# GpSimd multiplies row shares by column exponentials for two of four key heads of a product-key layer

## The chip, the cores and the metric

The kernel runs on one core of a Trainium2 chip. The metric is the device time of one execution in microseconds. A core has TensorE (PE, matmuls), VectorE (DVE), ScalarE (ACT), GpSimd (POOL) and SyncE (SP), which run on their own and meet at semaphores.

## The reference, cut to what matters

Two decoder layers over x of 2 x 1024 rows of 256: gated cross-attention to 154 context rows, then a gated feed-forward part. The change is in the feed-forward part of the first layer, a product-key expert layer with four heads:

```python
sim = einsum('pbthn,hkpn->pbthk', q, keys)          # 64 keys each for p = x, y
sx, ix = top_k(sim[0], 8);  sy, iy = top_k(sim[1], 8)
scores, pk = top_k(sx[..., :, None] + sy[..., None, :], 8)   # 8 of 64 pairs
w = silu(einsum('btd,bthkd->bthk', hidden, down_embed[indices]) * softmax(scores))
experts = einsum('bthk,bthkd->btd', w, up_embed[indices])
```

There are 1024 experts, index 64 ix + iy, so only 16 rows ix reach one of their own; the rest go to the last expert. Beside it stands a dense path with silu. The second layer then has an additive attention (a tanh of feature plus context row, for each of 154 context rows) and a mixture of 8 experts of which 2 are taken.

## The kernel before, in words

The 2048 rows are 16 tiles of 128 rows, one row of x to a partition. All is float32. After a short setup a "front" runs over the tiles i = 0 to 15 and overlaps several stages: attention of tile i+2, norms of tiles i+1 and i+3, the key layer of tile i, search of the best keys of tile i+1. Every engine has its program in one order written out by hand (`front_plain` for tiles 0 to 3, `front_tanh` for tiles 4 to 15), and each step waits on a semaphore of its producer. From tile 4 on, each front tile is fused with one round of 78 tanh rows of the second layer (ScalarE, L671, `tanh_rows`, a ring of 13 rows that TensorE consumes in L1739). These rounds need the features of a whole group of four tiles, so the first tile of a group (4, 8, 12) starts on ScalarE only when the last tile of the group before has been written (L1137). Tiles 14 and 15 have no attention steps left. After the front the routing and the expert tiles follow (L1937, L1957).

The key layer is dense: for each row of the tile VectorE makes a 4 x 16 x 64 array `b4` (in `big1`, 4096 words of a partition). `ffn_picked` (L1068) writes 1 where a pair is among the best eight. `ffn_columns` waits for the exponentials of ScalarE (`ffn_exp`, L630, into `e_in`) and multiplies by the column exponentials (L1073, 4096 elements). `ffn_gated` sums the softmax denominators (L1076), takes reciprocals (L1077), scales the row exponentials to row shares (L1079) and those for the last expert (L1080), and multiplies `b4` by the row shares (L1081, 4096 elements); three small steps for the last expert follow (L1083 to L1086). Then come `ffn_weigh_last` (L1090), `ffn_weigh` (L1094, products with TensorE's result), silu and sums (L1101 to L1121).

Around these stand, in VectorE's order: `att_shift` (L932 row maxima from PSUM, L935 subtraction, PSUM scores less row maxima), in plain tiles one of its two calls in front of `ffn_picked` and one behind it, in tanh tiles one between `ffn_picked` and `ffn_columns` and one in front of `ffn_gated`. `ffn_up` (L1013) and a norm stand between `ffn_columns` and the second shift in tanh tiles. GpSimd does only 1-element steps in the front: the inverse roots of the norms (L514 to L528).

`ffn_link` puts a semaphore wait of VectorE on its own instruction behind it.

Of the kernel before, what the change touches and what calls it, by code (L numbers as in the profile page):

```python
# [7 lines left out]
ALU = mybir.AluOpType  # L8
# [5 lines left out]
AX = mybir.AxisListType  # L14

P = 128
# [11 lines left out]
PH, NK = 4, 64  # L28
NE = 1024
NX = NE // NK  # L30
# [29 lines left out]
def build(nc, t, out):  # L60

    ctx = ExitStack()
    with ctx:
# [11 lines left out]
        def sem(name):  # L75
            return ctx.enter_context(nc.semaphore(name))
# [119 lines left out]
        big2 = words(PH * NE)  # L196
        up_act = big2[:, 0:FF]
        up_t = big2[:, FF:2 * FF]

        w1 = [words(DC * FF, front0 + k * DC * FF) for k in range(2)]  # L200
        w2 = words(E * FC * D, front0 + E * DC * FF)
# [101 lines left out]
        sims_read = sem("sims_read")  # L303
        e_in_ready = sem("e_in_ready")
        e_done = sem("e_done")
        g_made = sem("g_made")
        down_made = sem("down_made")
        u_ready = sem("u_ready")
# [57 lines left out]
        CONSTS = 8  # L366
        TABLES = 11
        A_STEPS = 4
        F_STEPS = 20
        N_STEPS = 2  # L370
        G_STEPS = 1

# [123 lines left out]
        def _(pool):  # L496
# [15 lines left out]
            def rstd_a(i):  # L512
                pool.wait_ge(a_var_ready, i + 1)
                nc.gpsimd.tensor_tensor(a_var, a_stat[:, 1:2], eps, ALU.add).then_inc(a_eps_added, 1)  # L514
                pool.wait_ge(a_eps_added, i + 1)
                nc.gpsimd.tensor_tensor(a_rstd, a_var, neg_half[:, 0:1], ALU.pow).then_inc(a_rstd_ready, 1)
# [7 lines left out]
            def rstd_n(i):  # L524
                pool.wait_ge(n_var_ready, i + 1)
                nc.gpsimd.tensor_tensor(n_var, n_stat[:, 1:2], eps, ALU.add).then_inc(n_eps_added, 1)
                pool.wait_ge(n_eps_added, i + 1)
                nc.gpsimd.tensor_tensor(n_rstd, n_var, neg_half[:, 0:1], ALU.pow).then_inc(n_rstd_ready, 1)  # L528

            def front_plain(i):  # L530
                j, m = i + 1, i + 3
                rstd_f(j)
                rstd_a(m)
                rstd_n(i)

            def front_tanh(i, one=True, three=True):
                j, m = i + 1, i + 3
                if one:
                    rstd_f(j)
                if three:  # L540
                    rstd_a(m)
                rstd_n(i)
# [51 lines left out]
        def _(act):  # L594
# [33 lines left out]
            def ffn_exp(i):  # L628
                act.wait_ge(e_in_ready, i + 1)
                nc.scalar.activation(e_in[:, :, :], e_in[:, :, :], ACT.Exp).then_inc(e_done, 1)  # L630
# [42 lines left out]
            def front_plain(i):  # L673
                j, l = i + 1, i + 2
                ffn_up_silu(i)
                att_exp(l, 0)
                ffn_exp(i)
                att_exp(l, 1)
                att_prob_t(l, 0)
                att_prob_t(l, 1)  # L680
                att_prob_t(l, 2)
                att_prob_t(l, 3)
                att_prob_t(l, 4)
                ffn_last_silu(i)
# [109 lines left out]
        def _(dve):  # L794
# [271 lines left out]
            def ffn_picked(i):  # L1066

                ffn_link(i, 11, nc.vector.tensor_tensor(b4, sc[:, PH:2 * PH, :].unsqueeze(2).broadcast_to([P, PH, NX, NK]),  # L1068
                                                        t16_.unsqueeze(3).broadcast_to([P, PH, NX, NK]), ALU.is_ge))

            def ffn_columns(i):
                dve.wait_ge(e_done, i + 1)
                nc.vector.tensor_tensor(b4, b4, e_in[:, :, 16:80].unsqueeze(2).broadcast_to([P, PH, NX, NK]), ALU.mult)  # L1073

            def ffn_gated(i):
                ffn_link(i, 12, nc.vector.tensor_reduce(den4, e_in[:, :, 80:88], AX.X, ALU.add))  # L1076
                ffn_link(i, 13, nc.vector.reciprocal(den4, den4))  # L1077
                d4 = den4.unsqueeze(2)
                nc.vector.tensor_tensor(e_in[:, :, 0:16], e_in[:, :, 0:16], d4.broadcast_to([P, PH, 16]), ALU.mult)  # L1079
                ffn_link(i, 14, nc.vector.tensor_tensor(e_in[:, :, 88:96], e_in[:, :, 88:96], d4.broadcast_to([P, PH, 8]), ALU.mult))  # L1080
                nc.vector.tensor_tensor(b4, b4, e_in[:, :, 0:16].unsqueeze(3).broadcast_to([P, PH, NX, NK]), ALU.mult)  # L1081

                ffn_link(i, 15, nc.vector.tensor_tensor(e_in[:, :, 88:96], e_in[:, :, 88:96], far_off.rearrange("p (h i) -> p h i", h=PH), ALU.mult))  # L1083
                ffn_link(i, 16, nc.vector.tensor_tensor(gb4, grid_sel.rearrange("p (h i j) -> p h i j", h=PH, i=8),
                                                        e_in[:, :, 88:96].unsqueeze(3).broadcast_to([P, PH, 8, 8]), ALU.mult))
                ffn_link(i, 17, nc.vector.tensor_tensor(gb4, gb4, e_in[:, :, 96:104].unsqueeze(2).broadcast_to([P, PH, 8, 8]), ALU.mult))  # L1086

            def ffn_weigh_last(i):
                dve.wait_ge(g_made, i + 1)
# [7 lines left out]
            def ffn_silu(i, k):  # L1097

                if k == 2:
                    dve.wait_ge(u_tanh, i * 3 + 1)  # L1100
                    nc.vector.scalar_tensor_tensor(grid, grid_rep, 1.0, grid_b, ALU.add, ALU.mult, accum_out=last_sum)  # L1101
                else:
                    dve.wait_ge(u_tanh, i * 3 + k + 2)
                    h = slice(k * 2 * NE, (k + 1) * 2 * NE)
                    v = nc.vector.scalar_tensor_tensor(big1[:, h], big2[:, h], 1.0, big1[:, h], ALU.add, ALU.mult)  # L1105
                    if k == 1:
                        ffn_link(i, 18, v)

            def ffn_last_sum(i):
                dve.wait_ge(u_tanh, i * 3 + 1)  # L1110
                ffn_link(i, 18, nc.vector.tensor_reduce(last_sum, grid_rep, AX.X, ALU.add))

            def ffn_sum(i, k, native=False):

                if k == 0 and native:
                    dve.wait_ge(u_tanh, i * 3 + 3)
                if k == 0:
                    ffn_link(i, 19, nc.vector.tensor_tensor(big1[:, 0:2 * NE], big1[:, 0:2 * NE], big1[:, 2 * NE:4 * NE], ALU.add))  # L1118
                else:
                    ffn_link(i, 20, nc.vector.tensor_tensor(big1[:, 0:NE], big1[:, 0:NE], big1[:, NE:2 * NE], ALU.add))  # L1120
                    nc.vector.tensor_scalar(big1[:, NE - 1:NE], big1[:, NE - 1:NE], last_sum, None, ALU.add).then_inc(w_ready, 1)  # L1121

            def ffn_w_t(i, k):
# [21 lines left out]
            def front_plain(i, u):  # L1145
                j, l, m = i + 1, i + 2, i + 3
                ffn_norm(j)
                att_norm(m)
                att_shift(l, 0)
                ffn_xn(j)  # L1150
                ffn_picked(i)
                att_shift(l, 1)
                ffn_columns(i)
                ffn_gated(i)
                ffn_weigh_last(i)
                ffn_weigh(i, 0)
                ffn_weigh(i, 1)
                att_scale(l)
                ffn_xn_t(j)
                ffn_last_sum(i)  # L1160
                att_xn(m)
                att_att_t(l)
                ffn_sum(i, 0, True)
                ffn_sum(i, 1)
                att_add(l)
                ffn_best(j)
                ffn_grid(j)
                ffn_shift(j)
                ffn_limits(j)
                ffn_add(i, True)  # L1170
                att_xn_t(m)
                last_norm(i)
                ffn_row_hits(j)
                last_xn(i)
                att_q(m)
                last_xn_t(i)
                ffn_row_limits(j)
                ffn_row_least(j)
                ffn_feat(i, u)

            def front_tanh(i, u, tanh, one, two, three):
                j, l, m = i + 1, i + 2, i + 3
                ffn_picked(i)
                if two:
                    att_shift(l, 0)
                ffn_columns(i)
# [889 lines left out]
```

## Time and profile before

| what | us |
|---|---|
| median of 3 runs | 1485.23 (1481.97 to 1487.43) |
| the profiled execution's own time | 1480.0 |
| its span, first to last instruction | 1478.2 |
| VectorE busy | 1006.4 (68%) |
| ScalarE busy | 1033.7 (70%) |
| TensorE busy | 1227.6 (83%), a modelled figure |
| GpSimd busy | 141.8 (10%) |

Shares of busy time are averages over stages; what bounds the front and what bounds the rest are different things. Idle time of an engine that nobody waits for costs nothing.

### The profile page before, as it was taken

What the parts mean: (1) busy time and instruction counts of PE and PEld (TensorE: products, weight loads), DVE (VectorE), ACT (ScalarE), POOL (GpSimd) and SP (SyncE); (2) the same over time, 40 slices, a digit from 0 to 9 for tenths busy, and PEclk for the clock granted to TensorE, in tenths of its full rate; (3) what the DMA queues carried; (4) which work ended last, traced back from release to release, by engine and by line L of the source; (5) the groups of instructions that cost most, each with busy time, mean ns of one, the idle gap of its engine ahead of it and who ended that gap; (6) DMA issues with size and microseconds to landing.
All of it is one profiled execution on the core that took longest, in us unless ns stands there. A gap on an engine that the chain in (4) does not pass through costs nothing.

```text
span 1478.2 us, 25560 instructions
## 1 busy us (share of the span) xinstructions
PE 1227.6 (83%) x8562; PEld 774.2 (52%) x8562; DVE 1006.4 (68%) x2379; ACT 1033.7 (70%) x1750; POOL 141.8 (10%) x186
## 2 busy tenths in 40 slices
PE   5577877788888889888888888776678989889997
PEld 2356655544444445454454544331235557789996
DVE  3578999879999979999998998866541103511211
ACT  0222433399999979999979999998898996223331
POOL 1000000000000000000000000000230111322222
PEclk9578889789999989999998999987779999999999
DMA  6960000000000000000000000007224334465562
GB/s 210 347 213 1 0 0 0 0 1 4 1 4 4 0 12 1 2 2 0 2 0 12 4 1 3 3 1 283 89 80 124 107 94 133 148 183 175 175 181 65
DMA packets 49507, 98.40 MB, mean 67 GB/s; under 512 B 6920, under 2 KB 39304, under 8 KB 42760
## 3 DMA queue, kind: packets, MB, share of 16 engines
q1 hardware_dynamic: 40680, 88.17, 17.5%
q0 software_dynamic: 7152, 8.53, 3.3%
q8 instruction: 51, 0.84, 0.2%
q10 hardware_dynamic: 1584, 0.53, 0.2%
q14 instruction: 40, 0.33, 0.1%
HBM read 67.74 MB, written 30.28 MB: 66 GB/s over the span
## 4 chain that ended last, share of the span: by engine, by line
DVE 34%; PE 29%; ACT 19%; issue 12%; POOL 2%; DMA 1%; DVEq 0%; ACTq 0%; SPq 0%; POOLq 0%
ACT arena L671 16%; PE pa L1937 7%; PE pf L1957 7%; DVE arena L1068 3%; PE pr L1739 3%; DVE arena L1073 3%; DVE arena L932 3%; DVE arena L1094 2%; DVE arena L1105 2%; PE pf L1725 2%; DVE arena L1118 2%; PE pa L1678 2%; DVE arena L935 1%; PE pf L1684 1%; DVE arena L1021 1%
## 5 line engine op out<-in xcount | busy, mean ns | idle before, releaser
L671 ACT ACTIVATE arena<-arena 128x512 f32<-128x512 f32 x1248 | 775.6, 715 | 45.3 <-DVE arena L1137 23.9
L1739 PE MATMUL pr<-arena 128*32 128x512 f32 x2496 | 352.9, 653 | 70.3 <-ACT arena L671 65.5
L1739 PEld LDWEIGHTS pr<-arena 128*32 128x32 f32 x2496 | 64.0, 113 | 245.7 <-ACT arena L671 174.4
L755 ACT ACTIVATE arena<-pa,arena 128x128 f32<-128x128 f32 x312 | 87.8, 377 | 138.2 <-PE pa L1937 137.7
L1937 PE MATMUL pa<-arena 128*128 128x128 f32 x1248 | 150.2, 279 | 11.4 <-ACT arena L755 8.8
L1937 PEld LDWEIGHTS pa<-arena 128*128 128x128 f32 x1248 | 147.7, 195 | 22.3 <-issue 17.6
L1957 PE MATMUL pf<-arena 128*128 x624 | 144.1, 383 | 0.6 <-issue 0.6
L1957 PEld LDWEIGHTS pf<-arena 128*128 128x128 f32 x624 | 116.4, 191 | 23.3 <-issue 7.7
L1478 DVE TENSOR_SCALAR arena<-arena 128x1 int32<-128x1 f32 x39 | 6.0, 154 | 149.5 <-PE pf L1924 149.5
L1492 DVE TENSOR_TENSOR arena<-pf,arena 128x256 f32<-128x256 f32 x39 | 16.6, 425 | 126.1 <-PE pf L1957 118.8
L577 POOL DMA_INDIRECT out<-arena x39 | 60.8, 1560 | 279.3 <-DVE arena L1494 262.7
L609 ACT ACTIVATE arena<-arena 128x1232 f32<-128x1232 f32 x32 | 39.1, 1223 | 52.9 <-DVE arena L935 52.9
L1684 PEld LDWEIGHTS pf<-arena 128*128 128x128 f32 x512 | 67.2, 215 | 14.3 <-issue 13.9
L1094 DVE TENSOR_TENSOR arena<-arena,pf 128x2048 f32<-128x2048 f32 x32 | 72.5, 2280 | 0.0
L1081 DVE TENSOR_TENSOR arena<-arena 128x4096 f32<-128x4096 f32 x16 | 70.8, 4425 | 0.6
L1073 DVE TENSOR_TENSOR arena<-arena 128x4096 f32<-128x4096 f32 x16 | 70.7, 4416 | 0.1
L1068 DVE TENSOR_TENSOR arena<-arena 128x4096 f32<-128x4096 f32 x16 | 70.7, 4417 | 0.0
L1684 PE MATMUL pf<-arena 128*128 128x128 f32 x512 | 69.3, 299 | 0.0
L1697 PE MATMUL pf<-arena 128*128 128x512 f32 x128 | 58.9, 602 | 1.3 <-DVE arena L1013 1.3
L1717 PE MATMUL pf<-arena 128*128 128x256 f32 x256 | 59.6, 379 | 0.0
L1702 PE MATMUL pf<-arena 128*128 128x256 f32 x256 | 58.8, 381 | 0.0
L1105 DVE SCALAR_TENSOR_TENSOR arena<-arena 128x2048 f32<-128x2048 f32 x24 | 53.8, 2285 | 3.4 <-ACT arena L641 3.4
(274 smaller groups left out, 1758.5 us busy)
## 6 DMA issues: line engine op xcount, KB each, us to landing
arena<-in_w SPq DMA_DIRECT2D x47, 1024.0 KB, 13.0
rows_d<-arena SPq DMA_DIRECT2D x1, 17028.0 KB, 61.1
arena<-rows_d SPq DMA_DIRECT2D x39, 132.0 KB, 4.1
arena<-in_x SPq DMA_DIRECT2D x2, 1024.0 KB, 12.3
rho_d<-arena SPq DMA_DIRECT2D x64, 20.0 KB
arena<-rho_d SPq DMA_DIRECT2D x4, 320.0 KB, 3.1
arena<-in_mask SPq DMA_DIRECT2D x2, 616.0 KB, 9.8
arena<-in_w_up_t SPq DMA_DIRECT2D x1, 1024.0 KB, 9.8
```

Source lines behind the costliest of these rows:

```text
L577: pool.indirect_dma_start(out=sum_d, out_offset=bass.IndirectOffsetOnAxis(ap=token, axis=0), in_=row_out[m % 2], in_offset=None, compute_o ...
L671: nc.scalar.activation(ring[:, k % RING, :], feat_t[:, u, c, :], ACT.Tanh, bias=col).then_inc(h_ready, 1)
L755: v = nc.scalar.activation(hid_t[m % 2][:, n], hid_acc[:, n], ACT.Gelu_apprx_tanh, bias=bias_up[:, bass.ds(e * FC + f, 1)])
L1068: ffn_link(i, 11, nc.vector.tensor_tensor(b4, sc[:, PH:2 * PH, :].unsqueeze(2).broadcast_to([P, PH, NX, NK]), t16_.unsqueeze(3).broadcast_ ...
L1073: nc.vector.tensor_tensor(b4, b4, e_in[:, :, 16:80].unsqueeze(2).broadcast_to([P, PH, NX, NK]), ALU.mult)
L1081: nc.vector.tensor_tensor(b4, b4, e_in[:, :, 0:16].unsqueeze(3).broadcast_to([P, PH, NX, NK]), ALU.mult)
L1094: nc.vector.tensor_tensor(bh, bh, pf_flat[:, 0:NE].unsqueeze(1).broadcast_to([P, 2, NE]), ALU.mult).then_inc(u_ready, 1)
L1105: v = nc.vector.scalar_tensor_tensor(big1[:, h], big2[:, h], 1.0, big1[:, h], ALU.add, ALU.mult)
L1684: v = mm(pf_flat[:, f * P:(f + 1) * P], w_up[:, k, f * P:(f + 1) * P], f_xn_t[:, k, :], start=k == 0, stop=k == 1)
L1739: v = mm(pr[32 * j:32 * j + 32, :], window[:, c, 31 - r:63 - r], ring[:, kk % RING, :], start=r == 0 and c == 0, stop=last)
L1937: v = mm(hid_acc[:, f * P:(f + 1) * P], w1[m % 2][:, k * FF + f * P:k * FF + (f + 1) * P], row_t[:, k * P:(k + 1) * P], start=k == 0, stop ...
L1957: v = mm(y_acc[m % 2], hid_t[m % 2][:, f * P:(f + 1) * P], w2[:, bass.ds((e * FC + f) * D, D)], start=f == 0, stop=f == FC - 1)
```

## The change

For key heads 2 and 3 GpSimd makes one array of 2 x 16 x 64 words, row share times column exponential (`share_product`), in an unused half of `big2`. VectorE multiplies `b4` of these heads by that array once; for heads 0 and 1 it goes on with two products, of 2048 elements each. The denominators and row shares are made in a step of their own (`ffn_shares`), ahead of an `att_shift`, and it is this step that now waits for ScalarE's exponentials. In plain tiles ScalarE makes those ahead of `att_exp(l, 0)` instead of behind it. GpSimd has the new step in its order: in plain tiles behind `rstd_a(m)`, in tanh tiles first.

```diff
+        product = big2[:, 2 * NE:4 * NE].rearrange("p (h x y) -> p h x y", h=2, x=NX)
@@ gpsimd
+            def share_product(i):
+                pool.wait_ge(row_share_ready, i + 1)
+                nc.gpsimd.tensor_tensor(product, e_in[:, 2:4, 16:80].unsqueeze(2).broadcast_to([P, 2, NX, NK]),
+                                        e_in[:, 2:4, 0:16].unsqueeze(3).broadcast_to([P, 2, NX, NK]), ALU.mult).then_inc(product_ready, 1)
+
             def front_plain(i):
                 j, m = i + 1, i + 3
                 rstd_f(j)
                 rstd_a(m)
+                share_product(i)
                 rstd_n(i)
 
             def front_tanh(i, one=True, three=True):
                 j, m = i + 1, i + 3
+                share_product(i)
                 if one:
                     rstd_f(j)
@@ scalar, front_plain
                 ffn_up_silu(i)
+                ffn_exp(i)
                 att_exp(l, 0)
-                ffn_exp(i)
                 att_exp(l, 1)
@@ vector
             def ffn_columns(i):
+                ffn_link(i, 15, nc.vector.tensor_tensor(b4[:, 0:2], b4[:, 0:2],
+                                                        e_in[:, 0:2, 16:80].unsqueeze(2).broadcast_to([P, 2, NX, NK]), ALU.mult))
+
+            def ffn_shares(i):
                 dve.wait_ge(e_done, i + 1)
-                nc.vector.tensor_tensor(b4, b4, e_in[:, :, 16:80].unsqueeze(2).broadcast_to([P, PH, NX, NK]), ALU.mult)
-
-            def ffn_gated(i):
                 ffn_link(i, 12, nc.vector.tensor_reduce(den4, e_in[:, :, 80:88], AX.X, ALU.add))
                 ffn_link(i, 13, nc.vector.reciprocal(den4, den4))
                 d4 = den4.unsqueeze(2)
-                nc.vector.tensor_tensor(e_in[:, :, 0:16], e_in[:, :, 0:16], d4.broadcast_to([P, PH, 16]), ALU.mult)
+                nc.vector.tensor_tensor(e_in[:, :, 0:16], e_in[:, :, 0:16], d4.broadcast_to([P, PH, 16]), ALU.mult).then_inc(row_share_ready, 1)
                 ffn_link(i, 14, nc.vector.tensor_tensor(e_in[:, :, 88:96], e_in[:, :, 88:96], d4.broadcast_to([P, PH, 8]), ALU.mult))
-                nc.vector.tensor_tensor(b4, b4, e_in[:, :, 0:16].unsqueeze(3).broadcast_to([P, PH, NX, NK]), ALU.mult)
+
+            def ffn_gated(i):
+                nc.vector.tensor_tensor(b4[:, 0:2], b4[:, 0:2], e_in[:, 0:2, 0:16].unsqueeze(3).broadcast_to([P, 2, NX, NK]), ALU.mult)
+                dve.wait_ge(product_ready, i + 1)
+                nc.vector.tensor_tensor(b4[:, 2:4], b4[:, 2:4], product, ALU.mult)
@@ vector, front_plain
                 ffn_picked(i)
+                ffn_shares(i)
                 att_shift(l, 1)
                 ffn_columns(i)
                 ffn_gated(i)
@@ vector, front_tanh
                 ffn_picked(i)
+                ffn_shares(i)
                 if two:
                     att_shift(l, 0)
                 ffn_columns(i)
```

The later links are renumbered by one, F_STEPS goes from 20 to 21.

## Rows read from the trace of the kernel before

**Rows 1.** The page, part 4: who holds the chain that ended last.
```profile
DVE 34%; PE 29%; ACT 19%; issue 12%; POOL 2%; DMA 1%; DVEq 0%; ACTq 0%; SPq 0%; POOLq 0%
```

**Rows 2.** Stretch, its us; busy PE, PEld, DVE, ACT, POOL; clock, DMA share, GB/s.
```profile
98.42:292.49 194.07, 148.26 (x959) 112.25 (x961) 175.88 (x379) 67.10 (x75) 8.95 (x20) 0.84 0.00 0
292.49:1004.00 711.51, 610.53 (x4528) 320.84 (x4520) 640.12 (x1225) 663.21 (x1017) 28.32 (x64) 0.95 0.01 3
1004.00:1478.00 474.00, 409.50 (x2714) 302.03 (x2714) 143.26 (x594) 288.22 (x638) 96.19 (x74) 0.92 0.46 143
...
415.92:474.71 58.79, 51.13 (x400) 27.48 (x398) 56.39 (x112) 55.93 (x86) 2.63 (x6) 0.99 0.01 3
...
533.40:599.50 66.10, 55.75 (x415) 30.36 (x414) 57.65 (x113) 63.70 (x99) 2.63 (x6) 0.94 0.03 7
```

**Rows 3.** DVE in order of time, tile 1 (plain): start, us, instruction.
```profile
148.03 4.42 DVE L1068 TENSOR_TENSOR arena<-arena 128x4096 f32<-128x4096 f32 x1
152.57 1.44 DVE L932 TENSOR_REDUCE arena<-pa 128x8 f32<-128x1232 f32 x1
154.05 1.50 DVE L935 TENSOR_TENSOR arena<-pa,arena 128x1024 f32<-128x1024 f32 x2
155.47 4.42 DVE L1073 TENSOR_TENSOR arena<-arena 128x4096 f32<-128x4096 f32 x1
159.81 0.18 DVE L1076 TENSOR_REDUCE arena<-arena 128x4 f32<-128x32 f32 x1
...
160.23 0.23 DVE L1079 TENSOR_TENSOR arena<-arena 128x64 f32<-128x64 f32 x1
...
160.59 4.42 DVE L1081 TENSOR_TENSOR arena<-arena 128x4096 f32<-128x4096 f32 x1
...
166.35 4.48 DVE L1094 TENSOR_TENSOR arena<-arena,pf 128x2048 f32<-128x2048 f32 x2
170.75 0.25 DVE L955 RECIPROCAL arena<-pa 128x16 f32<-128x16 f32 x1
```

**Rows 4.** ACT, then PE, in order of time, tile 1.
```profile
152.38 0.53 ACT L630 ACTIVATE arena<-arena 128x416 f32<-128x416 f32 x1
```
```profile
168.27 0.60 PE L1645 MATMUL pa<-arena 128*128 128x128 f32 x4
```

**Rows 5.** ACT, then DVE, in order of time, tile 6: the last expert's tanh.
```profile
439.66 0.42 ACT L634 ACTIVATE arena<-arena 128x256 f32<-128x256 f32 x1 [1.25 <-DVE arena L1090]
```
```profile
440.46 0.42 DVE L1101 SCALAR_TENSOR_TENSOR arena<-arena 128x256 f32<-128x256 f32 x1
```

**Rows 6.** Waits of DVE in 292 to 1004, then timeline rows of tiles 4, 14, 15.
```profile
DVE arena L1013 <- ACT arena L613: 18.2, 5, 6.0
```
```profile
321.81 0.69 DVE L946 COPY arena<-pa 104x512 f32<-104x512 f32 x1 [0.64 <-PE pa L1624]
```
```profile
920.16 0.43 DVE L1101 SCALAR_TENSOR_TENSOR arena<-arena 128x256 f32<-128x256 f32 x1 [2.70 <-ACT arena L634]
...
974.09 0.43 DVE L1101 SCALAR_TENSOR_TENSOR arena<-arena 128x256 f32<-128x256 f32 x1 [3.55 <-ACT arena L634]
```

**Rows 7.** POOL by line (min/median/max ns), then DVE and POOL in order of time.
```profile
L528 POOL TENSOR_TENSOR arena<-arena x16: 550/962/966, 137.2 to 1000.3; 128x1 f32<-128x1 f32 x16
```
```profile
L522 POOL TENSOR_TENSOR arena<-arena x16: 548/551/602, 58.5 to 911.0; 128x1 f32<-128x1 f32 x16
```
```profile
188.17 0.68 DVE L1057 TENSOR_TENSOR arena<-arena 128x512 f32<-128x512 f32 x1
```
```profile
188.30 0.96 POOL L528 TENSOR_TENSOR arena<-arena 128x1 f32<-128x1 f32 x1
```
```profile
1000.32 0.55 POOL L528 TENSOR_TENSOR arena<-arena 128x1 f32<-128x1 f32 x1
```

**Rows 8.** Groups of POOL by line: busy us, mean ns of one, idle before.
```profile
L499 POOL MEMSET arena<- 128x1024 f32 x1 | 1.0, 957 | 0.0
...
L505 POOL MEMSET arena<- 128x256 f32 x1 | 0.3, 304 | 0.0
```

More of the change, by code:

```diff
@@ L305, in build @@
         e_done = sem("e_done")
+        row_share_ready = sem("row_share_ready")
+        product_ready = sem("product_ready")
         g_made = sem("g_made")
@@ L368, in build @@
         A_STEPS = 4
-        F_STEPS = 20
+        F_STEPS = 21
         N_STEPS = 2
@@ L1078, in ffn_gated @@
                 d4 = den4.unsqueeze(2)
-                nc.vector.tensor_tensor(e_in[:, :, 0:16], e_in[:, :, 0:16], d4.broadcast_to([P, PH, 16]), ALU.mult)
+                nc.vector.tensor_tensor(e_in[:, :, 0:16], e_in[:, :, 0:16], d4.broadcast_to([P, PH, 16]), ALU.mult).then_inc(row_share_ready, 1)
                 ffn_link(i, 14, nc.vector.tensor_tensor(e_in[:, :, 88:96], e_in[:, :, 88:96], d4.broadcast_to([P, PH, 8]), ALU.mult))
-                nc.vector.tensor_tensor(b4, b4, e_in[:, :, 0:16].unsqueeze(3).broadcast_to([P, PH, NX, NK]), ALU.mult)
-                ffn_link(i, 15, nc.vector.tensor_tensor(e_in[:, :, 88:96], e_in[:, :, 88:96], far_off.rearrange("p (h i) -> p h i", h=PH), ALU.mult))
-                ffn_link(i, 16, nc.vector.tensor_tensor(gb4, grid_sel.rearrange("p (h i j) -> p h i j", h=PH, i=8),
+            def ffn_gated(i):
+                nc.vector.tensor_tensor(b4[:, 0:2], b4[:, 0:2], e_in[:, 0:2, 0:16].unsqueeze(3).broadcast_to([P, 2, NX, NK]), ALU.mult)
+                dve.wait_ge(product_ready, i + 1)
+                nc.vector.tensor_tensor(b4[:, 2:4], b4[:, 2:4], product, ALU.mult)
+                ffn_link(i, 16, nc.vector.tensor_tensor(e_in[:, :, 88:96], e_in[:, :, 88:96], far_off.rearrange("p (h i) -> p h i", h=PH), ALU.mult))
+                ffn_link(i, 17, nc.vector.tensor_tensor(gb4, grid_sel.rearrange("p (h i j) -> p h i j", h=PH, i=8),
                                                         e_in[:, :, 88:96].unsqueeze(3).broadcast_to([P, PH, 8, 8]), ALU.mult))
-                ffn_link(i, 17, nc.vector.tensor_tensor(gb4, gb4, e_in[:, :, 96:104].unsqueeze(2).broadcast_to([P, PH, 8, 8]), ALU.mult))
+                ffn_link(i, 18, nc.vector.tensor_tensor(gb4, gb4, e_in[:, :, 96:104].unsqueeze(2).broadcast_to([P, PH, 8, 8]), ALU.mult))
             def ffn_weigh_last(i):
@@ L1106, in ffn_silu @@
                     if k == 1:
-                        ffn_link(i, 18, v)
+                        ffn_link(i, 19, v)
             def ffn_last_sum(i):
                 dve.wait_ge(u_tanh, i * 3 + 1)
-                ffn_link(i, 18, nc.vector.tensor_reduce(last_sum, grid_rep, AX.X, ALU.add))
+                ffn_link(i, 19, nc.vector.tensor_reduce(last_sum, grid_rep, AX.X, ALU.add))
             def ffn_sum(i, k, native=False):
@@ L1117, in ffn_sum @@
                 if k == 0:
-                    ffn_link(i, 19, nc.vector.tensor_tensor(big1[:, 0:2 * NE], big1[:, 0:2 * NE], big1[:, 2 * NE:4 * NE], ALU.add))
+                    ffn_link(i, 20, nc.vector.tensor_tensor(big1[:, 0:2 * NE], big1[:, 0:2 * NE], big1[:, 2 * NE:4 * NE], ALU.add))
                 else:
-                    ffn_link(i, 20, nc.vector.tensor_tensor(big1[:, 0:NE], big1[:, 0:NE], big1[:, NE:2 * NE], ALU.add))
+                    ffn_link(i, 21, nc.vector.tensor_tensor(big1[:, 0:NE], big1[:, 0:NE], big1[:, NE:2 * NE], ALU.add))
                     nc.vector.tensor_scalar(big1[:, NE - 1:NE], big1[:, NE - 1:NE], last_sum, None, ALU.add).then_inc(w_ready, 1)
```

## The prediction

> **What bounds the kernel now.** I read the chain that ended last first: VectorE holds the largest part of it, 34%, so a cheaper VectorE can pay [rows 1]. The busy table by stretch says where. In the four plain tiles VectorE is busy 175.9 of 194.1 us and ScalarE only 67.1: VectorE is the bound. In an inner tanh tile VectorE is busy 56.4 of 58.8 us and ScalarE 55.9: VectorE sets the pace, and ScalarE has some 2.9 us of air. In the first tile of a group (4, 8, 12) the tile takes 66.1 us, ScalarE is busy 63.7 of it and VectorE 57.7: ScalarE is the bound. Behind 1004 us VectorE works 143 of 474 us, and nothing is changed there [rows 2]. So VectorE sets the pace in eleven tiles, 0 to 3, 5 to 7, 9 to 11 and 13, and only what one of these gives is worth anything. Tiles 14 and 15 go by ScalarE, whose tanh VectorE waits for at L1101 [rows 6].
>
> **What goes and what comes on VectorE.** Removed are L1073 and L1081, 4096 elements each. From the start of L1073 to that of L1076 pass 4.34 us, and L1081 has the same length [rows 3]: 8.69 us together. Added are three products of 2048 elements. L1094, two of that size back to back, takes 166.35 to 170.75, that is 2.20 each [rows 3]: 6.60 us. One more wait of VectorE on its own instruction stands behind the new columns product; I estimate it at 0.12 (an end that the next instruction otherwise overlaps: 4.42 long against 4.34 from start to start, and a little for the semaphore) [rows 3]. The gain is S = 8.69 - 6.60 - 0.12 = 1.97 us a tile. The share steps (L1076 to L1080, 0.78 us from 159.81 to 160.59) only move. They now wait for ScalarE's exponentials (L630). In tile 1 these began at 152.38, just at the end of L1068 (152.45) [rows 3, 4]; one place further ahead on ScalarE they come an attention exponential earlier, under L1068, and in tanh tiles they are ordered ahead of most of the round's rows. That costs nothing; without the cover of L1068 it would be their own 0.53 us [rows 4].
>
> **GpSimd's product, T.** The trace has no large GpSimd product. Its memsets of 1024 and 256 elements take 957 and 304 ns, so 0.85 ns an element and 0.09 fixed [rows 8]: 1.83 us for one pass over 2048 elements. A product reads two operands and writes one. With all three passes side by side T is 1.83, with both reads after each other and the write beside them 3.57, with all three after each other 5.31. I take the middle of the last two, T = 4.44.
>
> The Trainium skill (GPSIMD Engine Reference, Performance versus the Vector engine) gives 4497 ns for a GpSimd add of 2048 float32 elements against 2293 on VectorE; the trace agrees on the VectorE side (2.28 us as the last of L1094's pair [rows 3]). By 4.50 the sum below would be 4.6 instead of 5.3 us.
>
> **Does it hide?** GpSimd starts when L1079 is done. Counted from the start of L1076: L1079 ends at 0.65 (160.23 + 0.23 - 159.81), I add 0.08 for the semaphore, so 0.73. Behind the share steps (0.78) comes an `att_shift` in both orders, 2.90 us from the start of L932 to that of L1073 [rows 3], so the columns product is due at 3.68. GpSimd alone, T = 4.44, would be done at 5.17, well ahead of the first use of its array (3.68 + 2.32 + 2.20 = 8.20). By the semaphores it hides, with 3 us to spare.
>
> But the two engines get in each other's way. L528 and L522 are the same operation on one element. L522 takes 551 ns, L528 takes 962; the one L528 of 550 is that of the last tile, at 1000.32. In the others, L1057 of VectorE, a product with both inputs in SBUF, started at 188.17 and ran to 188.85, and L528 started at 188.30 and ended at 189.26; in the last tile no L1057 runs [rows 7]. So GpSimd's read stands still while VectorE reads two SBUF inputs. L522, beside a reduction out of PSUM, is not touched. I take it that it holds the other way round too: while GpSimd's product runs, the columns product, two inputs in SBUF, can't start. L932 and L935 read their large operand from PSUM and go through. Then the columns product starts at 5.17 instead of 3.68: B = 0.73 + T - 3.68 = T - 2.95 = 1.49 us of new idle time, in VectorE, with all of the rest of its tile queued behind.
>
> The Trainium skill (SBUF — State Buffer, Who interferes with whom) has the rule: a VectorE instruction with two SBUF inputs and a GpSimd instruction that reads SBUF exclude each other for the whole instruction, and the one that starts first wins. By that rule, the gain is what is forecast here; without it, it is rival 1.
>
> **The sum.** Net gain a tile is S - B = 1.97 - 1.49 = 0.48 us, in general 4.92 - T. Over eleven tiles 5.3 us. New waits: in plain tiles the attention chain starts 0.78 later, since its shift does. TensorE's L1645 ends at 168.87 in tile 1, then at 169.65, and VectorE's L955 (170.75) then comes at 170.27: still no wait [rows 3, 4]. In inner tanh tiles ScalarE waits 1.25 us for L1090; that shrinks to 0.8 and nothing more [rows 5]. The first tiles of a group give nothing: VectorE waits there up to 6.0 us for ScalarE at L1013, which swallows B, and what gated saves behind it (0.78 + 4.35 - 4.40 = 0.73) only lengthens the wait of 0.64 at L946 for ScalarE's exponentials [rows 6]. In tiles 14 and 15 no shift covers GpSimd, so the columns product ends at 0.73 + 4.44 + 2.32 = 7.49 instead of 4.34, 3.15 later, of which gated gives 0.73 back; the 2.4 left are inside the waits of 2.70 and 3.55 at L1101 [rows 6]. The inverse roots queued behind the product on GpSimd (L520, L514) have inputs that VectorE makes later than 5.17 in tanh tiles, and in plain tiles they stand ahead of it. No DMA is moved. So the profiled 1480.0 goes to 1474.7, and the median of 1485.2, 5.2 above it, to about 1480.
>
> **Rivals.**
> 1. *No blocking of VectorE* (only GpSimd stands still, or VectorE reads on), or T under 2.95. For it: the rows show only GpSimd waiting. Then S = 1.97 counts, but other chains come up. In tile 6 L1090 would be done 1.97 earlier, ScalarE's L634 only 1.25 earlier, and L1101, which has little but L984 and a copy between, waits about 0.4: 1.57 in each of seven tanh tiles, 11.0. In plain tiles 1 and 2 L955 would come at 168.8 and wait until 169.65, 1.1 each; tiles 0 and 3 give 1.9 each: 5.9. Together 16.9 us: 1468. Chance 0.20.
> 2. *GpSimd slower than three passes* (its inner operand is a broadcast of one word over 64, the other one over rows). The place is the columns product; the gain is gone from T = 4.92 and measurably negative from 5.6. With four passes, T = 7.05: 11 x 2.13 = 23 us slower, 1509. Nothing in the trace speaks for it but that no such operation is in it. Chance 0.12.
> 3. *L935 is blocked as well*: its row maxima are in SBUF. It is due at 0.78 + 1.48 = 2.26 and would start at 5.17: 2.91 lost, net -0.94 a tile, 10.3 us slower, 1496. Against it: only one of its inputs is in SBUF. No GpSimd step overlaps an L935 in the rows. Chance 0.13.
> 4. *Something else moves*, TensorE's clock or an order, of either sign and a few us: 0.05.
>
> **How the numbers follow.** The forecast has 0.50. Its own range is that of T: 3.57 gives 1.35 a tile, capped at 1.1 in two plain tiles, 14.3 us, 1471; 5.31 gives -0.39, 4.3 us slower, 1489.5. All cases but rival 2 lie between 1467 and 1496, and I take that as the range. About 0.5% (7.4 us) can be told from no change. In the forecast that needs T under 4.25, a third of its chance: faster 0.16 + 0.20 = 0.36. Slower: rival 3 and most of rival 2, 0.23. The rest, 0.41, is within 0.5%.
>
> **What would show it.** In the profile after: L1079's successor on GpSimd, 128x2048, of 3.6 to 5.3 us (T). VectorE idle or stretched by T - 2.95 ahead of or inside the columns product, and nothing ahead of L935 (B, against rivals 1 and 3). VectorE busy less by about 2 us a tile. Plain tiles of about 50.6 instead of 51.1 us, inner tanh tiles of 58.3 instead of 58.8, group-first tiles unchanged at 66. No wait at the second product of gated. It is wrong if T is outside these bounds, if the blocked instruction is another one, or if the product starts so late that it meets the gated product instead.

## The result and the profile after

The changed kernel takes 1466.1 us (median of 4 runs, 1465.4 to 1466.9) against 1484.1 of the kernel before (1482.0 to 1487.4): a ratio of 0.9879, 95% interval 0.9863 to 0.9895, 18.0 us faster. Forecast were 5.3 us and a range down to 1467. The two profiled executions are 1480.0 and 1465.4, 14.6 us apart. The kernel before scatters more: the execution profiled before was one of its shorter ones.

The page, part 4, of the changed kernel, beside [rows 1]:

```profile
PE 34%; DVE 30%; ACT 22%; issue 9%; POOL 2%; DMA 1%; ACTq 1%; DVEq 0%; SPq 0%; POOLq 0%
```

VectorE has lost the first place in the chain to TensorE. The busy table of the changed kernel: plain tiles, all of the front behind them, tile 6 (columns as in [rows 2]):

```profile
98.11:282.60 184.49, 139.38 (x959) 104.53 (x962) 169.48 (x384) 67.00 (x75) 23.56 (x24) 0.88 0.00 0
282.60:990.30 707.70, 612.90 (x4528) 321.98 (x4520) 628.29 (x1237) 662.91 (x1017) 76.10 (x76) 0.95 0.01 3
407.40:465.97 58.57, 51.94 (x410) 28.00 (x406) 55.06 (x113) 55.31 (x86) 6.30 (x7) 0.99 0.01 3
```

Against [rows 2], the four plain tiles got 9.6 us shorter and all that follows in the front only 3.8 (711.5 to 707.7), though each tile had the same work taken from it. VectorE's busy time in plain tiles fell by 6.4; TensorE's granted clock rose there from 0.84 to 0.88.

Tile 1 on VectorE, in order of time, beside [rows 3]; L1078 is the old L1068:

```profile
145.72 4.42 DVE L1078 TENSOR_TENSOR arena<-arena 128x4096 f32<-128x4096 f32 x1
150.18 0.19 DVE L1087 TENSOR_REDUCE arena<-arena 128x4 f32<-128x32 f32 x1
...
150.61 0.22 DVE L1090 TENSOR_TENSOR arena<-arena 128x64 f32<-128x64 f32 x1
...
152.53 1.51 DVE L945 TENSOR_TENSOR arena<-pa,arena 128x1024 f32<-128x1024 f32 x2
153.96 2.75 DVE L1082 TENSOR_TENSOR arena<-arena 128x2048 f32<-128x2048 f32 x1
156.74 2.29 DVE L1094 TENSOR_TENSOR arena<-arena 128x2048 f32<-128x2048 f32 x1
158.95 2.28 DVE L1096 TENSOR_TENSOR arena<-arena 128x2048 f32<-128x2048 f32 x1
...
162.29 0.36 DVE L1105 TENSOR_SCALAR arena<-arena,pf 128x256 f32<-128x256 f32 x1
```

And GpSimd in the same tile:

```profile
150.91 3.65 POOL L535 TENSOR_TENSOR arena<-arena 128x2048 f32<-128x2048 f32 x1 [7.56 <-DVE arena L1090]
```

The reader is to see three things. GpSimd starts 0.73 behind the start of the share steps (150.91 - 150.18), as forecast, and takes 3.65 us, not 4.44. L942 and L945, which read PSUM, run through GpSimd's product at their old lengths. The columns product L1082, due at 153.96 while GpSimd reads until 154.56, shows as 2.75 us, where its median is 2.28 without a GpSimd product (e2 below): it is held 0.47, inside its own row, with no idle time ahead of it. The second and third product are not held. From L1078 to L1105 pass 16.57 us, where the same piece took 18.05 before (L1068 at 148.03 [rows 3] to the old L1090 at 166.08): 1.48 us of VectorE's time a tile.

### The profile page after: what moved, and what is told of

Same layout as the page of the kernel before. It is cut to its first block, busy times and chain, and to the rows that moved or that the text cites. A ratio compares the mean times of both kernels' runs of the same rounds, so it can differ in the third digit from the quotient of the medians.

```text
span 1463.6 us, 25616 instructions
## 1 busy us (share of the span) xinstructions
PE 1221.3 (83%) x8562; PEld 768.9 (53%) x8562; DVE 988.1 (68%) x2395; ACT 1033.4 (71%) x1750; POOL 204.2 (14%) x202
## 4 chain that ended last, share of the span: by engine, by line
PE 34%; DVE 30%; ACT 22%; issue 9%; POOL 2%; DMA 1%; ACTq 1%; DVEq 0%; SPq 0%; POOLq 0%
ACT arena L681 18%; PE pa L1954 8%; PE pf L1974 7%; PE pr L1756 5%; PE pf L1701 2%; DVE arena L1120 2%; DVE arena L1133 2%; DVE arena L1078 2%; PE pf L1742 2%; DVE arena L942 2%; PE pf L1719 2%; DVE arena L1109 2%; PE pa L1645 1%; DVE arena L1082 1%; DVE arena L1135 1%
## 5 line engine op out<-in xcount | busy, mean ns | idle before, releaser
L535 POOL TENSOR_TENSOR arena<-arena 128x2048 f32<-128x2048 f32 x16 | 58.5, 3657 | 148.2 <-DVE arena L1090 148.2
L1701 PEld LDWEIGHTS pf<-arena 128*128 128x128 f32 x512 | 65.9, 211 | 14.6 <-issue 14.2
L1078 DVE TENSOR_TENSOR arena<-arena 128x4096 f32<-128x4096 f32 x16 | 70.6, 4415 | 0.0
L1120 DVE SCALAR_TENSOR_TENSOR arena<-arena 128x2048 f32<-128x2048 f32 x24 | 53.8, 2284 | 3.4 <-ACT arena L651 3.4
L942 DVE TENSOR_REDUCE arena<-pa 128x8 f32<-128x1232 f32 x32 | 46.0, 1438 | 10.5 <-PE pa L1630 9.0
```

What stands on the lines that cost most here:

```text
L942: att_link(i, g + 1, nc.vector.tensor_reduce(row_max.rearrange("p (k j) -> p k j", k=4), sc, AX.X, ALU.max))
L1701: v = mm(pf_flat[:, f * P:(f + 1) * P], w_up[:, k, f * P:(f + 1) * P], f_xn_t[:, k, :], start=k == 0, stop=k == 1)
```

## The experiments

Each kernel was timed against the kernel before. Times are medians, and intervals are 95% ones of the ratio.

**Order alone, no GpSimd product, GpSimd writing, dense operands.** Four kernels on the changed one. The first has both full products back and none on GpSimd; `ffn_columns` and `ffn_gated` multiply all four heads again, and `ffn_shares` stays in its new place. The others (arguments shortened to `...`):

```diff
 e2, share_product and ffn_gated
-                pool.wait_ge(row_share_ready, i + 1)
-                nc.gpsimd.tensor_tensor(product, ...).then_inc(product_ready, 1)
+                pass
-                dve.wait_ge(product_ready, i + 1)
-                nc.vector.tensor_tensor(b4[:, 2:4], b4[:, 2:4], product, ALU.mult)
+                nc.vector.tensor_tensor(b4[:, 2:4], b4[:, 2:4], b4[:, 2:4], ALU.mult)
 e3, share_product
-                nc.gpsimd.tensor_tensor(product, ...).then_inc(product_ready, 1)
+                nc.gpsimd.tensor_tensor(row_match[:, 0:1], neg_half[:, 0:1], neg_half[:, 0:1], ALU.mult)
+                nc.gpsimd.memset(arena[:, 52064:53200].bitcast(BF16), 0.001)
+                nc.gpsimd.memset(big2[:, 2 * NE:4 * NE], 0.001).then_inc(product_ready, 1)
 e4, share_product
-                nc.gpsimd.tensor_tensor(product, ...).then_inc(product_ready, 1)
+                nc.gpsimd.tensor_tensor(big2[:, 2 * NE:4 * NE], de[:, :, :].rearrange("p c n -> p (c n)"),
+                                        ue[:, :, :].rearrange("p c n -> p (c n)"), ALU.mult).then_inc(product_ready, 1)
```

> The order alone: shares and ScalarE's exponentials early as in the changed kernel, but VectorE does both full products of 4096 elements and GpSimd makes no product. Theory (the gain is VectorE work taken away): no gain; one wait on its own instruction more in each of eleven tiles, 0.12 x 11 = 1.3 us slower than before, within 0.2% of it. Rival (the new order itself helps, since plain tiles gained up to 3.8 us where the product accounts for 1.5): at least 4 us faster than before.

Measured: 1483.8 against 1484.0, ratio 0.9991 (0.9969 to 1.0013). The order by itself gives nothing that can be measured: the medians differ by 0.3 us, and the interval ends at 4.6 us faster, a quarter of the gain.

> VectorE's instructions as in the changed kernel (three products of 2048 elements), but GpSimd makes no product; the last of the three multiplies the heads' own array by itself, so the row and column factors of heads 2 and 3 are left out. Theory (VectorE is held until GpSimd's read ends): the columns product falls from 2.75 to 2.28 us in covered tiles and from 5.75 to 2.28 in tiles 14 and 15; 0.47 x 11 = 5.2 us faster than the changed kernel, about 1461. Rival (VectorE is no longer the bound at this point, ScalarE and TensorE take over): the same time as the changed kernel within 2 us.

Measured: 1466.2, ratio 0.9867 (0.9825 to 0.9909). The hold is gone, as the theory had it, and the time is that of the changed kernel, as the rival had it: the hold of 0.47 us a tile costs nothing that can be measured. The stretches say the same: plain tiles 184.0 us against 184.5, tiles 4 to 12 545.3 against 544.8. Without the hold VectorE waits 1.0 us in the plain tiles for the attention's output, a wait that the changed kernel doesn't show.

> GpSimd writes about as long as the product took (a tiny product, a memset of 2272 bf16 and one of 2048 float32, 3.6 to 4 us by 0.85 ns an element), but reads nothing; VectorE multiplies heads 2 and 3 by that constant, so their row and column factors are left out. Theory (it is GpSimd's reading that excludes a VectorE product of two SBUF inputs): the columns product takes 2.28 us everywhere, in tiles 14 and 15 too, and the time is that of the kernel without a GpSimd product. Rival (any GpSimd work on SBUF does it): 2.7 or more in covered tiles, 5 or more in tiles 14 and 15, time as in the changed kernel.

Measured: 1467.1, ratio 0.9870 (0.9829 to 0.9911). GpSimd was busy 1.99 + 1.81 us with its memsets and held nobody.

> GpSimd's product takes two dense arrays of 2048 words (weights) instead of the two broadcast views; the factors of heads 2 and 3 are left out. Theory (time per element is two reads after each other, whatever the view): 3.66 us again and the time of the changed kernel. Rival (the broadcast of one word over 64 saves reads; a dense product takes 4.5 us, as the Trainium skill, GPSIMD Engine Reference, Performance versus the Vector engine, has it for an add): the columns product is held 0.84 us longer, 3.6 us, and the kernel is 0.84 x 11 = 9 us slower than the changed one.

Measured: 1475.8, ratio 0.9916 (0.9885 to 0.9947), slower than the changed kernel by 9.7 us between the medians and by 5.5 by the two ratios. The rival holds in the length and in the hold, and about in the price. The lines of the two instructions (min/median/max in ns), first of the changed kernel, GpSimd then VectorE:

```profile
L535 POOL TENSOR_TENSOR arena<-arena x16: 3650/3657/3668, 103.5 to 943.8; 128x2048 f32<-128x2048 f32 x16
```
```profile
L1082 DVE TENSOR_TENSOR arena<-arena x16: 2739/2754/5751, 106.6 to 943.9; 128x2048 f32<-128x2048 f32 x16
```

With dense operands:

```profile
L535 POOL TENSOR_TENSOR arena<-arena x16: 4503/4550/4577, 104.3 to 955.1; 128x2048 f32<-128x2048 f32 x16
```
```profile
L1082 DVE TENSOR_TENSOR arena<-arena x16: 3609/3658/6644, 107.3 to 955.1; 128x2048 f32<-128x2048 f32 x16
```

And VectorE's columns product beside memsets, where GpSimd only writes:

```profile
L1083 DVE TENSOR_TENSOR arena<-arena x16: 2280/2282/2294, 107.5 to 945.0; 128x2048 f32<-128x2048 f32 x16
```

GpSimd takes 4.55 us for a dense product and 3.66 for the one of the change, in which one operand is one word repeated 64 times and the other is 64 words repeated over 16 rows; which of the two saves the time these runs don't separate. The hold follows one for one: GpSimd +0.89, the columns product +0.90 in its median. The largest values are those of tiles 14 and 15, where no shift lies between; there nearly all of GpSimd's time is hold (5.75 - 2.28 = 3.47 of 3.66). With memsets the largest value is 2.29. So it is GpSimd's reading that excludes a VectorE product of two SBUF inputs, and it excludes it until it is done.

The Trainium skill (SBUF — State Buffer, Who interferes with whom) has this rule, also that a GpSimd instruction that only writes doesn't contend; these runs agree, with 2.28 us for VectorE's columns product beside memsets, 2.75 beside the change's product and 3.66 beside the dense one. Its 4497 ns for a dense add (GPSIMD Engine Reference, Performance versus the Vector engine) agrees with 4.55 here.

Of the 11.9 us between the two profiles 7.5 lie in the plain tiles (192.0 against 184.5), more than 4 x 0.90: there VectorE also waits again for the output projection and for the key scores, two waits that the section on TensorE's clock takes up:

```profile
DVE arena L976 <- PE pa L1675: 2.1, 2, 1.4
...
DVE arena L1027 <- PE pa L1707: 1.0, 1, 1.0
```

**One part alone.** e5 keeps the old functions in tanh tiles, e6 in plain ones (with the wait counts of the shares and the product less by four):

```diff
 e5, vector, front_tanh (and share_product taken out of GpSimd's front_tanh)
                 ffn_picked(i)
-                ffn_shares(i)
 ...
-                ffn_columns(i)
+                old_columns(i)
 ...
-                ffn_gated(i)
+                old_gated(i)
 e6: the same in front_plain, and ffn_exp(i) behind att_exp(l, 0) again
```

> The change in tiles 0 to 3 alone; tiles 4 to 15 keep both full products and the old place of the shares. Theory (in plain tiles VectorE's work less its hold is 1.5 us a tile, and TensorE at its lower clock held VectorE for 3.7 us more in the four tiles of the kernel before, which goes with it): the stretch of plain tiles 9 to 10 us shorter than in the profile before, the rest as before: about 10 of the 18 us of the whole change, 1474. Rival (the gain is spread as the sum has it, four of eleven tiles): 6 us, 1478.

> The change in tiles 4 to 15 alone; tiles 0 to 3 as before. Theory (ScalarE, which waited 1.1 to 1.3 us a tile for L1090, becomes the bound, and tile 14 gets longer): 4 us, up to 8 if TensorE's clock falls kindly, 1476 to 1480. Rival (seven tiles by 1.5 us): 10.5 us, 1473.5.

Measured: plain tiles alone 1473.7, ratio 0.9919 (0.9892 to 0.9945), 10 us faster, with 185.1 us from tile 0 to tile 4 against 194.1. Tanh tiles alone 1479.4 against 1483.6, ratio 0.9982 (0.9959 to 1.0005): 4 us by the medians, 3 by the ratio, and by its interval not apart from nothing. Four plain tiles gave more than half of the whole; both theories hold. The plain tiles of e6 are those of the kernel before, so its profile is a second look at them: 197.4 us against 194.1, with longer waits of VectorE for the output projection and for the key scores (us in total, times, longest; in the profile before they were 2.6 and 1.1):

```profile
DVE arena L975 <- PE pa L1689: 4.3, 4, 1.6
...
DVE arena L1026 <- PE pa L1721: 2.1, 3, 1.0
```

**Less work for VectorE still.** e11 is e2 without its last product, 2.2 us less a tile again:

```diff
-                dve.wait_ge(product_ready, i + 1)
-                nc.vector.tensor_tensor(b4[:, 2:4], b4[:, 2:4], product, ALU.mult)
```

> The changed kernel without GpSimd's product and without the third product of VectorE, so that heads 2 and 3 go without their row and column factors: 2.2 + 0.47 us less on VectorE a tile. Theory (in tanh tiles ScalarE is the bound since the change): the stretch from tile 4 to tile 13 stays within 2 us of the changed kernel's 544.8, and only plain tiles get shorter, by at most 8 us. Rival (VectorE is still the bound in inner tanh tiles): that stretch is 10 us or more shorter.

Measured: 1465.3, ratio 0.9871 (0.9842 to 0.9901), the changed kernel's time within 1 us. From tile 4 to 13 pass 542.0 us against 544.8. Plain tiles did not get shorter either (184.8), which I had not expected: VectorE waits there for the attention's output (the old L955, 10.8 us in four tiles). The first of the waits of VectorE in plain tiles of e11 (total us, times, longest):

```profile
DVE arena L963 <- PE pa L1658: 10.8, 4, 2.9
```

So the change took as much from VectorE as there was to take. With TensorE's clock as it is, the next microsecond of VectorE is worth nothing in either kind of tile.

**TensorE's clock.** In plain tiles of the kernel before VectorE waited for TensorE's output projection (L1658) and for its scores against the keys (L1690), both of which stand behind the projection of the key layer's queries (L1678). In total (us, times, longest):

```profile
DVE arena L966 <- PE pa L1658: 2.6, 3, 1.3
...
DVE arena L1017 <- PE pa L1690: 1.1, 2, 1.0
```

No such row is left in the changed kernel. TensorE in tile 1 of the kernel before:

```profile
171.51 0.44 PE L1651 MATMUL pa<-arena 128*128 128x128 f32 x2 [2.64 <-DVE arena L956]
171.84 2.71 PE L1678 MATMUL pa<-arena 128*128 128x128 f32 x16
174.48 1.22 PE L1656 MATMUL pa<-arena 1*128 1x256 f32 x2
175.63 2.08 PE L1658 MATMUL pa<-arena 128*128 128x256 f32 x4
```

and of the changed kernel (L1695 is the old L1678, L1675 the old L1658):

```profile
167.72 0.44 PE L1668 MATMUL pa<-arena 128*128 128x128 f32 x2 [1.48 <-DVE arena L966]
168.05 2.05 PE L1695 MATMUL pa<-arena 128*128 128x128 f32 x16
170.04 0.69 PE L1673 MATMUL pa<-arena 1*128 1x256 f32 x2
170.66 1.14 PE L1675 MATMUL pa<-arena 128*128 128x256 f32 x4
```

The same four matmul records (the last row of each) take 2.08 us at the lower of TensorE's two levels (1.2 GHz) and 1.14 at the higher (2.4 GHz): the granted clock is 0.61 from 171.84 to 177.50 before and 1.00 from 168.05 to 171.63 after. Before, TensorE stood 2.64 us for VectorE's `att_scale` and then fell; since the change VectorE comes sooner, TensorE stands 1.48 and keeps its clock. In tiles 0 to 3 the query projection (L1678) took 3.34, 2.71, 2.05 and 3.49 us behind gaps of 3.44, 2.64, 2.61 and 3.43, and since the change 2.05 in all four, behind gaps of 0.94 to 1.48. The mean clock of the stretch doesn't tell this: the plain tiles of e5 are those of the changed kernel, take 185.1 us without either wait, and have 0.83 in the profile. Five kernels test this with matmuls whose result nobody reads, or that are overwritten by the same numbers:

```diff
 e7 (on the kernel before) and e8 (on the changed one): front_plain, ffn_g
+                if again:
+                    for k in range(DC):
+                        mm(pf[:, 0, :], f_xn_t[:, k, :], de[:, k, 0:512], start=k == 0, stop=k == 1)
+                    for k in range(DC):
+                        mm(pf[:, 1, :], f_xn_t[:, k, :], de[:, k, 512:1024], start=k == 0, stop=k == 1)
 e9 (on the kernel before): front_plain
+            def keep_busy(acc, n):
+                for _ in range(n):
+                    mm(acc, w_down[:, 0, 0:P], w_down[:, 0, :], start=True, stop=True)
                 ffn_turn(j)
+                keep_busy(pa[:, 3, D:2 * D], 3)
                 att_o(l)
 e10 (on the changed kernel): front_plain, then front_tanh
                 ffn_out(i, 1)
+                keep_busy(pf[:, 1, 0:D], 4)
                 att_q(m)
+                keep_busy(pf[:, 1, 0:D], 3)
                 last_turn(i)
 ...
                 rows(68, ROUND)
+                keep_busy(pf[:, 1, 0:D], 2)
                 last_turn(i)
 e12: e9 and e10 together, on the kernel before
```

> The kernel before, and in plain tiles TensorE does the product of ffn_g twice (16 more float32 matmul halves of 512 columns, 3.6 us), in the 3.2 us in which it waits for the attention exponentials; the first result is overwritten by the same numbers. Theory (the lower granted clock, 0.84 in this stretch, follows TensorE's gap, and VectorE then waits for the output projection and the key search matmuls): clock over 0.88 in the stretch, those waits (2.6 and 1.1 us) gone, 3 to 6 us faster than before. Rival (the clock there doesn't depend on the gap, or those waits are not on the path): no gain, and up to 0.4 x 4 = 1.6 us slower, since the second pass ends 0.4 late.

Measured: 1485.3 against 1483.6, ratio 1.0001 (0.9988 to 1.0015). No gain, as the rival had it, and the waits grew, to 7.1 and 1.9 us. The profile says why: TensorE came 0.8 us sooner, the attention chain of VectorE did not, and so the gap behind which the slow matmuls stand got longer, 3.44 us in all four tiles. TensorE in tile 1 of e7:

```profile
173.44 0.69 PE L1651 MATMUL pa<-arena 128*128 128x128 f32 x2 [3.44 <-DVE arena L956]
173.92 3.63 PE L1678 MATMUL pa<-arena 128*128 128x128 f32 x16
```

> The changed kernel with the same repeated product of TensorE in plain tiles, in a gap of 4.5 us. Theory (the changed kernel has no waits of VectorE for slow matmuls left there): the same time as the changed kernel within 2 us. Rival (there is still something to gain from the clock): 3 us or more faster, under 1463.

Measured: 1469.2, 3 us slower than the changed kernel in its own runs; a miss of 1 us beyond the theory's 2, and no gain.

> The kernel before with three throwaway matmuls of 256 columns (about 1.4 us, into an unused half bank) ahead of att_o in plain tiles, so that TensorE's wait for L956, 2.6 us before, shrinks to about 1.2. Theory (in the kernel before it is this gap behind which the slow matmuls stand for which VectorE waits; the changed kernel closed it to 1.5 us by bringing L956 forward): L1678 takes 2.05 us instead of 2.7 to 3.6, the waits of VectorE at L966 and L1017 (3.7 us in the profile before) are gone, and the kernel is 3 to 6 us faster than before. Rival (the clock falls there for another reason): waits and time as before.

Measured: 1476.3 against 1484.4, ratio 0.9951 (0.9935 to 0.9967), 8 us faster, more than expected. In its profile plain tiles take 190.6 us against 194.1 and VectorE's two waits are 0.7 and 0.2. TensorE in tile 1 of e9, the fillers in the first row:

```profile
166.52 1.46 PE L1702 MATMUL pa<-arena 128*128 128x256 f32 x6
167.82 0.60 PE L1645 MATMUL pa<-arena 128*128 128x128 f32 x4
170.79 0.44 PE L1651 MATMUL pa<-arena 128*128 128x128 f32 x2 [2.37 <-DVE arena L956]
171.12 2.05 PE L1678 MATMUL pa<-arena 128*128 128x128 f32 x16
```

The gap shrank only to 2.37, not to 1.2 as I had put it: VectorE's row came at the same place of its tile, but TensorE got to the fillers 1.0 us sooner than before. Still the clock held, in three of four tiles (2.05 us for L1678; 3.64 in tile 3). The slow matmuls and the waits for them go together. The gap's length alone doesn't tell which tile is slow: tile 2 of the kernel before stood 2.61 us and kept its clock.

> The changed kernel with throwaway matmuls of 256 columns at the ends of tiles: four ahead of att_q and three behind it in plain tiles, two ahead of last_turn in tanh tiles, all inside gaps of TensorE (2.9, 1.6 and 1.5 us). Theory (what limits tiles now is TensorE at 1.2 GHz at tile ends: 2.08 us instead of 1.16 for the feature matmuls in all plain and some tanh tiles, with the score matmuls behind them): 1.16 everywhere, VectorE's wait at L1152 falls from 1.0 to about 0.2 in plain tiles, 4 to 8 us faster than the changed kernel. Rival (the gaps are of no account for the clock, or the fillers themselves delay the chain): no gain or slower.

Measured: 1453.9 against 1484.4, ratio 0.9802 (0.9777 to 0.9827): 12 us faster than the changed kernel between the medians, beyond what was expected, and the fastest version here. Feature matmuls at the end of tile 1 of the changed kernel and the scores behind them:

```profile
185.26 2.08 PE L1742 MATMUL pf<-arena 128*128 128x128 f32 x8 [0.52 <-DVE arena L1014]
187.27 1.41 PE L1627 MATMUL pa<-arena 32*128 32x308 f32 x8
188.61 1.21 PE L1630 MATMUL pa<-arena 128*128 x4
```

and of e10:

```profile
184.93 1.16 PE L1746 MATMUL pf<-arena 128*128 128x128 f32 x8 [0.52 <-DVE arena L1014]
186.01 0.80 PE L1627 MATMUL pa<-arena 32*128 32x308 f32 x8
186.75 0.70 PE L1630 MATMUL pa<-arena 128*128 x4
```

The granted clock from the first of these rows on is 0.50 in the changed kernel (185.26 to 189.61) and 1.00 in e10 (184.93 to 187.28). In the profile of e10 the feature matmuls take 1.16 us in every one of the 16 tiles; plain tiles take 178.5 us, 6.0 less than in the changed kernel, and the granted clock there is 0.93.

> The kernel before with all the throwaway matmuls: three ahead of att_o in plain tiles, four ahead of att_q and three behind it in plain tiles, two ahead of last_turn in tanh tiles. Against the changed kernel with its fillers (1453.9 us) it gives what the change is worth with TensorE's clock held up in both. Theory (in plain tiles VectorE's work less its hold, 1.5 us a tile; in inner tanh tiles ScalarE's wait for L1090, 1.1 to 1.3 us a tile, is all that there is to gain; tile 14 gives nothing): 4 x 1.5 + 7 x 1.2 = 14.4 us, so about 1468. Rival (the change's gain was mostly clock): less than 8 us, under 1462.

Measured: 1470.9 against 1483.6, ratio 0.9919 (0.9893 to 0.9945). Against the 1453.9 of e10 the change is worth 17 us by the medians and 13.4 between the two profiled executions (1467.7 and 1454.3; plain tiles 186.1 and 178.5 at clocks 0.94 and 0.93). The two were timed at different times, each against the kernel before. The rival falls: with TensorE's clock held up at the tile ends in both, the change keeps its worth. In plain tiles it isn't held up all through e12: L1678 takes 3.3 us in tiles 1 to 3, and 1.9 us of VectorE's two waits are left (3.7 before), so up to 1.9 of the 7.6 us between the plain tiles are still those waits. The seven inner tanh tiles are clean in both, and the change takes 1.04 to 1.21 us off each, 8.2 in all. That is ScalarE's wait for the old L1090, 1.09 to 1.27 us in each of them in e12, as in tile 6:

```profile
430.74 0.42 ACT L634 ACTIVATE arena<-arena 128x256 f32<-128x256 f32 x1 [1.26 <-DVE arena L1090]
```

## Why the prediction was wrong

**The step that failed: T.** "I take the middle of the last two, T = 4.44." It measured 3.66 (3.57 was one of the two values I had put by, reads after each other and the write beside). I named the broadcast operands only as a danger (rival 2); it was the reverse. The dense product of e4 takes 4.55, so 3.57 came near 3.66 by luck: reads after each other and the write beside, whatever the view, is not what e4 shows. The hold was 0.47 instead of 1.49 us, 1.02 a tile or 11.2 us over eleven tiles. T makes 0.78 of the 1.02: by my own formula with 3.66 the net gain is 4.92 - 3.66 = 1.26. Measured is 1.48 to 1.50, since the columns product is due 0.10 later than I had it (3.78 behind the share steps' start) and is held 0.13 less than from there to the end of GpSimd's row. S = 1.97 stands: 1.50 + 0.47. T alone would not have carried the forecast to the result: with 3.57, my sum gave 1471.

**Right.** VectorE is held by GpSimd's read, in the columns product, and not in L935; the row showed it only the other way round, and e3 and e4 confirm it. Group-first tiles gave next to nothing (tiles 4, 8, 12: +0.6, -0.2, -0.1 us of length). The product is done before its use, by 4.4 us in tile 1 (154.56, 158.95) where I had 3.0. e4, with T = 4.55, is nearly the case that I forecast: 1477.3 against 1480.0 between the profiles, 8.2 us between the medians, where my sum gives about 4.

**A second step that failed, "New waits: ... still no wait", plain tiles.** Right that L955's successor doesn't wait. But I put at nothing what stands behind TensorE's gap. The 3.7 us of VectorE waiting at L966 and L1017 were in the trace, and the slow matmuls beside them; I put TensorE's clock under "something else moves", at 0.05 and a few us of either sign. 4 x 1.5 + 3.7 = 9.7 is the measured 9.6 of the plain stretch; e9 shows these waits fall from 3.7 to 0.9 us when the clock is kept in three tiles of four, without any change on VectorE.

**A third, "1.57 in each of seven tanh tiles".** I let the net gain pass in full below a cap of 1.57 (the place is rival 1; the range of T has 1.35 a tile). Measured over the tiles 5, 6, 7, 9, 10, 11 and 13 the gain is 5.7 us, not 7 x 1.5. ScalarE's wait of 1.1 to 1.3 us for the old L1090, which five of them had before (not 7 and 11), is gone in all, and that was the cap, as the 1.04 to 1.21 us a tile between e12 and e10 show. Row of ScalarE in tile 6 of the changed kernel, beside [rows 5]:

```profile
430.75 0.41 ACT L644 ACTIVATE arena<-arena 128x256 f32<-128x256 f32 x1
```

and VectorE now waits for it, by a little:

```profile
431.19 0.42 DVE L1116 SCALAR_TENSOR_TENSOR arena<-arena 128x256 f32<-128x256 f32 x1 [0.18 <-ACT arena L644]
```

The rest of the shortfall is TensorE's clock at the borders of tiles. From 1.5 us before the start of tiles 5, 6 and 11 of the changed kernel to 2.5 behind it the granted clock is 0.60, 0.70 and 0.81, and ScalarE waits there 2.65, 2.38 and 2.60 us for TensorE to free a row of the ring; at tiles 7, 9, 10 and 13 the clock is 1.00 and the wait 0.8 to 1.2. In the kernel before two tiles were low, 7 and 11 (0.57, with 2.64 and 2.62 us). Which tiles fall differs from kernel to kernel. That e11 and e2 give nothing more shows the cap; that e10 gives 12 us shows what holds the tiles now.

**Tile 14** took 55.1 us instead of 53.4. I had let the hold of 3.5 us vanish in the wait at L1101, and it did (the wait is 3.05). The tile is as long in e2 without any GpSimd product (55.0), so the hold isn't the cause. TensorE's clock there is 0.87 against 0.95, but it isn't all of it: in e12 and e10 the clock is 0.93 in both, and the tile takes 52.4 and 53.8. The cause stays open.

**Sizes that add up.** Profile to profile: forecast 5.3, plus 11.2 for the hold that didn't come (8.6 of it T), plus 3.7 for the waits in plain tiles, less 4.8 in inner tanh tiles, less 1.5 for tiles 14 and 15, gives 13.9 of the measured 14.6 (most of the rest lies ahead of and behind the front). The other 3.4 of the 18.0 us lie in the execution profiled before, 4.1 us under its median; the changed kernel's was 0.7 under its own. The profile of e6 shows where such a difference can lie: the same plain tiles took 3.3 us more there, with 6.4 us of the two waits instead of 3.7. That it lay there in the other executions of the kernel before is not shown, as they have no trace. If it did, the plain tiles typically gain nearer 13 us than 9.6. The 11.2 is time that VectorE got, not all of it time of the kernel: the 4.8 taken off again is the part of it that came up against ScalarE's cap and TensorE's clock.

**Rival 1** had the nearest time, 1468, and not by its mechanism: VectorE is held, and T is over 2.95. Its plain tiles were too small (5.9 against 9.6 us), its inner tanh tiles too large (11.0 against 5.7), and that the two errors cancel is luck.

## What to carry to other kernels

GpSimd's product here ran free beside VectorE's instructions on PSUM (L942, L945) and held the one with two SBUF inputs: count the cover from the rows that lie between, and set GpSimd's reading time against it, for the views that it really reads. When an engine is made faster, look one engine further: here TensorE's gap for VectorE set TensorE's clock, and ScalarE's wait for VectorE of some 1.2 us a tile was the cap. Once both were used up, a few idle matmuls in TensorE's gaps gave 12 us, two thirds of what the change had given.

## What the runs showed of the hardware

- A GpSimd product of 2048 float32 takes 4.55 us with two dense operands and 3.66 with one word repeated 64 times as one operand and 64 words repeated over 16 rows as the other.
- The exclusion goes both ways, and a long wait can land on a tiny step. In tile 14 of the changed kernel VectorE's two products start just ahead of GpSimd's add of one element, which takes 2.14 us instead of 0.19. VectorE, then GpSimd:

```profile
896.30 2.26 DVE L1094 TENSOR_TENSOR arena<-arena 128x2048 f32<-128x2048 f32 x1
```
```profile
896.46 2.14 POOL L523 TENSOR_TENSOR arena<-arena 128x1 f32<-128x1 f32 x1 [4.04 <-DVE arena L990]
898.68 2.48 POOL L525 TENSOR_TENSOR arena<-arena 128x1 f32<-128x1 f32 x1
```

- A VectorE subtraction with its large operand in PSUM and a small one in SBUF (L945) runs beside GpSimd's reading at its full pace: its larger instruction takes 1.22 us, as before.
- A held instruction shows as a longer one (5.75 us for 2.28 of work), not as idle time of its engine.
- TensorE's granted clock fell behind some of its gaps for VectorE and not behind others: the query projection took 3.63 us behind 3.44 us of standing (e7) and 2.05 behind 1.48 (changed kernel), but also 2.05 behind 2.61 (tile 2 of the kernel before) and 3.64 behind 2.14 (tile 3 of e9).
